# Shared expert's upward products in three single-rate passes from the second chunk on, rows split per chunk

### Which function is being tuned?

```python
x = x + attn(layernorm(x))            # gated recurrence along each sequence
x = x + xattn(ctx, layernorm(x))      # dynamic time warping: rows of ctx summed along the best path
x = x + ffn(layernorm(x))             # shared expert + one of 7 routed experts per row

def swiglu(h, w1, w2, w3):
    return silu(h @ w1.T) * (h @ w3.T) @ w2.T     # 128 -> 352 -> 128
p, sel = top1(sigmoid(clip(x @ router.T + bias)))
total  = 0.5 + p
ffn    = 0.5 / total * swiglu(x, shared) + p / total * swiglu(x, expert[sel])
```

### What was edited?

The products of `up` for chunks 1 to 7 become three single-rate passes each: high weights by high rows, low weights by high rows, high weights by low rows. Chunk 0 stays float32. For this the shared weights are split too: `PIECES` has 10 blocks as before and two more (512 and 192 columns, `sh_hi`, `sh_lo`), which are issued between steps 30, 28 and 26 of the backward walk. The rows of a chunk are split by `split_x`: an ACT cast of `xT` to `xT_hi`, then a DVE subtraction to `xT_lo`, in two buffers. It is called for chunk 1 after `up(0, 2)`, for chunk 2 after `up(1, 2)`, and for chunks 3 to 7 after `up(c, 1)` and `down_all(c - 1)` of the chunk before, a third of a chunk sooner.

```diff
--- before.py
+++ after.py
@@ -622,6 +622,8 @@
         loan = sb("loan", [P, NT, D])
         w13_hi = sb("w13_hi", [P, NE, 2 * HID], F32R)
         w13_lo = sb("w13_lo", [P, NE, 2 * HID], F32R)
+        sh_hi = sb("sh_hi", [P, 2 * HID], F32R)
+        sh_lo = sb("sh_lo", [P, 2 * HID], F32R)
 
         with ExitStack() as st:
             ROWS = [slice(0, 16), slice(16, 28), slice(28, 32)]
@@ -675,25 +677,32 @@
             splits = -(-NE * 2 * HID // CW)
             weights = {}
 
-            def block(k):
-                return slice(k * CW, min((k + 1) * CW, NE * 2 * HID))
+            def pieces(flats, wide, loads):
+
+                cuts = [slice(a, min(a + CW, loads[1] * wide)) for a in range(0, loads[1] * wide, CW)]
+                return [tuple(f[:, a] for f in flats) + (loads[0][a.start // wide], loads[0][(a.stop - 1) // wide]) for a in cuts]
+
+            PIECES = pieces((raw_flat, hi_flat, lo_flat), 2 * HID, (m_w13, NE))
+            PIECES += pieces((w13_sh, sh_hi, sh_lo), 2 * HID, ({0: m_w13[SH]}, 1))
+
+            def rest_bank(k):
+                return LOW[k % len(LOW)][:, 0:PIECES[k][0].shape[1]]
 
             def high_part(k):
 
-                a = block(k)
-                after(act, m_w13[a.start // (2 * HID)], m_w13[(a.stop - 1) // (2 * HID)])
-                weights["hi", k] = act_done(act.copy(hi_flat[:, a], raw_flat[:, a]))
-                o = LOW[k % len(LOW)][:, 0:a.stop - a.start]
-                after(pe, m_w13[a.start // (2 * HID)], m_w13[(a.stop - 1) // (2 * HID)], weights.get(("lo", k - len(LOW))))
-                pe_done(pe.matmul(o, ident[:, :], raw_flat[:, a], start=True, stop=False))
+                raw, hi, lo, m1, m2 = PIECES[k]
+                after(act, m1, m2)
+                weights["hi", k] = act_done(act.copy(hi, raw))
+                o = rest_bank(k)
+                after(pe, m1, m2, weights.get(("lo", k - len(LOW))))
+                pe_done(pe.matmul(o, ident[:, :], raw, start=True, stop=False))
                 pe.wait_ge(*weights["hi", k])
-                weights["rest", k] = pe_done(pe.matmul(o, minus_r[:, :], hi_flat[:, a], start=False, stop=True))
+                weights["rest", k] = pe_done(pe.matmul(o, minus_r[:, :], hi, start=False, stop=True))
 
             def low_part(k):
 
-                a = block(k)
                 act.wait_ge(*weights["rest", k])
-                weights["lo", k] = act_done(act.copy(lo_flat[:, a], LOW[k % len(LOW)][:, 0:a.stop - a.start]))
+                weights["lo", k] = act_done(act.copy(PIECES[k][2], rest_bank(k)))
 
             def gates(k):
 
@@ -779,6 +788,12 @@
                 after(dve, m)
                 m = dve_done(dve.scalar_tensor_tensor(junk[:, :], odd[:, :], W[:, i + 1:i + 2], dF[:, i, :], ALU.is_le, ALU.mult,
                                                       accum_out=W[:, i:i + 1]))
+                if i % 2 == 0 and 16 < i <= 30:
+                    k = splits + (30 - i) // 2
+                    if k < len(PIECES):
+                        high_part(k)
+                    if splits < k <= len(PIECES):
+                        low_part(k - 1)
                 if i == 16:
                     after(pe, m)
                     keep_busy(16)
@@ -831,6 +846,8 @@
         middle = sb("middle", [P, NT])
         reach = sb("reach", [P, NT])
         shift = sb("shift", [P, NT])
+        xT_hi = sb("xT_hi", [P, 2, CW], F32R)
+        xT_lo = sb("xT_lo", [P, 2, CW], F32R)
         XB = 12
         xs = sb("xs", [P, XB, ROW])
         h = sb("h_ffn", [P, 2, KC, CW])
@@ -923,6 +940,14 @@
             pe.matmul(o, a_hi, b_hi, start=True, stop=False, skip_group_check=True)
             pe.matmul(o, a_hi, b_lo, start=False, stop=False, skip_group_check=True)
             return pe.matmul(o, a_lo, b_hi, start=False, stop=True, skip_group_check=True)
+
+        def split_x(c):
+
+            b, a = c % 2, slice(c * CW, (c + 1) * CW)
+            after(act, old("xT", c), old("up", c - 2))
+            m = mark("xT_hi", c, act_done(act.copy(xT_hi[:, b, :], xT[:, a])))
+            after(dve, m)
+            mark("xT_lo", c, dve_done(dve.tensor_tensor(xT_lo[:, b, :], xT[:, a], xT_hi[:, b, :].bitcast(F32), ALU.subtract)))
 
         def logits(c):
 
@@ -1017,15 +1042,22 @@
         def up(c, k):
 
             j, kw = c * KC + k, KW[k]
-            xc = xT[:, c * CW:(c + 1) * CW]
+            b = c % 2
+            xc = xT_hi[:, b, :], xT_lo[:, b, :]
+            raw = xT[:, c * CW:(c + 1) * CW]
             a, u = (2 * j) % NR, (2 * j + 1) % NR
             wa = slice(k * P, k * P + kw)
             wu = slice(HID + k * P, HID + k * P + kw)
-            pe.wait_ge(*old("xT", c))
-            after(pe, m_w13[SH], free.get(("ring", a)))
-            m_a = pe_done(pe.matmul(RING[a][0:kw, :], w13_sh[:, wa], xc, start=True, stop=True))
-            after(pe, free.get(("ring", u)))
-            m_u = pe_done(pe.matmul(RING[u][0:kw, :], w13_sh[:, wu], xc, start=True, stop=True))
+            if c == 0:
+                after(pe, m_w13[SH], old("xT", c), free.get(("ring", a)))
+                m_a = pe_done(pe.matmul(RING[a][0:kw, :], w13_sh[:, wa], raw, start=True, stop=True))
+                after(pe, free.get(("ring", u)))
+                m_u = pe_done(pe.matmul(RING[u][0:kw, :], w13_sh[:, wu], raw, start=True, stop=True))
+            else:
+                after(pe, old("xT_hi", c), old("xT_lo", c), free.get(("ring", a)))
+                m_a = pe_done(three(RING[a][0:kw, :], (sh_hi[:, wa], sh_lo[:, wa]), xc))
+                after(pe, free.get(("ring", u)))
+                m_u = mark("up", c, pe_done(three(RING[u][0:kw, :], (sh_hi[:, wu], sh_lo[:, wu]), xc)))
             after(act, m_a, free.get(("g", j % 2)))
             m_g = free[("ring", a)] = act_done(act.activation(g[0:kw, j % 2, :], RING[a][0:kw, :], ACT.Silu))
             return m_u, m_g
@@ -1076,12 +1108,16 @@
                 multiply(c, 0, *last)
                 if c:
                     m_y = down_all(c - 1, m_h)
+                if 2 <= c < NC - 1:
+                    split_x(c + 1)
                 yield
                 last, m_up = m_up, up(c, 2)
                 m_mid = multiply(c, 1, *last)
                 if c >= 2:
                     finish_x3(c - 1, m_y)
                 last = m_up
+                if c < 2:
+                    split_x(c + 1)
                 yield
             finish_shared(m_mid, multiply(NC - 1, KC - 1, *last))
```

### Where does the old version spend its time?

One profiled execution on the slowest core, in us unless ns is written; L12 is line 12 of the kernel. 1 busy time (PEld: TensorE's weight loads), 2 busy tenths in 40 slices (PEclk: granted clock), 3 DMA queues, 4 the chain that ended last, 5 costly groups with the idle time before them and its releaser, 6 DMA issues.

```text
span 297.2 us, 5888 instructions
## 1 busy us (share of the span) xinstructions
PE 251.6 (85%) x1482; PEld 190.3 (64%) x1486; DVE 200.7 (68%) x827; ACT 151.5 (51%) x427; POOL 149.7 (50%) x221
## 2 busy tenths in 40 slices
PE   7877989877469107899999979999899999999992
PEld 2344777756135003456777746666899999999992
DVE  4999897691399988779858573676455555555550
ACT  2756998633679220447655441222356565565641
POOL 7697675446000000113117677764047777777777
PEclk9977999999859755999999989999999999999998
DMA  7999821122110000000012121235624535444430
GB/s 194 313 328 390 291 54 35 38 49 51 27 55 0 0 1 0 2 0 1 1 39 72 37 66 53 89 101 117 161 29 69 62 60 71 57 64 58 43 34 7
DMA packets 35664, 23.16 MB, mean 78 GB/s; under 512 B 8384, under 2 KB 32960, under 8 KB 35520
## 3 DMA queue, kind: packets, MB, share of 16 engines
q1 hardware_dynamic: 27864, 18.15, 21.7%
q0 software_dynamic: 6496, 4.24, 10.6%
q10 hardware_dynamic: 1272, 0.40, 0.6%
HBM read 14.53 MB, written 8.50 MB: 78 GB/s over the span
## 4 chain that ended last, share of the span: by engine, by line
PE 57%; DVE 17%; POOL 10%; issue 7%; DMA 4%; ACT 3%; ACTq 1%; SPq 1%; DVEq 0%; POOLq 0%
PE bank L1026 7%; PE bank L1028 7%; POOL out L1361 7%; PE bank L1014 6%; PE bank L1306 5%; PE bank L923 3%; PE bank L878 3%; PE bank L924 3%; PE bank L925 3%; PE bank L1314 3%; PE bank L366 3%; PE bank L433 3%; PE bank L669 2%; DVE R L738 2%; DMA bo<-in_b_o 2%
## 5 line engine op out<-in xcount | busy, mean ns | idle before, releaser
L1361 POOL DMA_INDIRECT out<-loan,xs x38 | 58.8, 1548 | 32.6 <-issue 17.7
L178 POOL TENSOR_TENSOR rstds<-ve,half 128x4 f32<-128x4 f32 x24 | 24.8, 1033 | 48.1 <-DVE ve L176 37.5
L1005 POOL DMA_INDIRECT routed<-pay,pos_i x32 | 31.5, 986 | 12.3 <-issue 6.4
L1030 ACT ACTIVATE loan<-bank 128x512 f32<-128x512 f32 (+1 forms) x24 | 14.2, 593 | 38.6 <-PE bank L1026 24.9
L1306 PE MATMUL bank<-w_sb,h_ffn 128*128 (+1 forms) x228 | 31.8, 275 | 1.4 <-ACT h_ffn L1336 1.4
L1345 DVE TENSOR_TENSOR loan<-bank,loan 128x352 f32<-128x352 f32 x38 | 19.9, 525 | 17.4 <-ACT loan L1325 17.4
L1306 PEld LDWEIGHTS bank<-w_sb,h_ffn 128*128 128x128 f32 (+1 forms) x228 | 28.4, 191 | 2.6 <-issue 1.9
L923 PE MATMUL bank<-w_hi,xs_hi 128*128 x76 | 27.7, 365 | 0.8 <-DVE xr L1130 0.8
L1026 PE MATMUL bank<-xT,w_sh 128*128 128x512 f32 (+1 forms) x48 | 26.2, 628 | 0.7 <-ACT xT L918 0.7
L1100 ACT CAST xs_hi<-bank 128x128 fp32r<-128x128 f32 x38 | 10.1, 267 | 31.7 <-PE bank L1306 28.5
L1104 DVE TENSOR_TENSOR xs_lo<-bank,xs_hi 128x128 fp32r<-128x128 f32 x38 | 11.0, 290 | 21.6 <-ACT xs_hi L1100 21.6
(11 more groups left out here) (229 smaller groups left out, 638.3 us busy)
## 6 DMA issues: line engine op xcount, KB each, us to landing
xs<-routed SPq DMA_DIRECT2D x38, 65.0 KB, 2.0
w_sb<-in_w SPq DMA_DIRECT2D x7, 352.0 KB, 7.8
xr<-in_x SPq DMA_DIRECT2D x8, 256.0 KB, 5.7
cn<-in_ctx SPq DMA_DIRECT2D x8, 256.0 KB, 6.1
cT<-in_ctxT SPq DMA_DIRECT2D x8, 256.0 KB, 6.1
out<-xr SPq DMA_DIRECT2D x8, 256.0 KB, 2.5
w_sb<-in_w SPq DMA_DIRECT2D x8, 192.0 KB, 9.4
dist<-d SPq DMA_DIRECT2D x7, 128.0 KB, 2.0
```

The costliest lines, as they stand in the source:

```text
L178: return pool_done(pool.tensor_tensor(rstds[:, k, s], ve[:, k, s], half[:, s], ALU.pow))
L1005: pool.indirect_dma_start(routed, bass.IndirectOffsetOnAxis(ap=pos_i[:, n:n + 1], axis=0), pay[:, n, :], None, bounds_check=TABLE - 1).the ...
L1361: pool.indirect_dma_start(out_rows, bass.IndirectOffsetOnAxis(ap=xs[:, s % XB, ROW - 1:ROW].bitcast(U32), axis=0), y[:, s % 4, :], None, b ...
```

### How fast was the old version?

| | |
|---|---|
| median of 3 runs | 299.32 us (298.58 to 299.93) |
| the profiled execution | 298.4 us, span from first to last instruction 297.2 us |
| PE busy | 251.6 us (85% of the span) |
| DVE busy | 200.7 us (68%) |
| ACT busy | 151.5 us (51%) |
| POOL busy | 149.7 us (50%) |
| mean granted clock of PE | 0.933 of full speed |

### What was predicted before the run?

Puts and the rank chain, not the full PE, were taken to set the stage's end: tile 0's transpose 3.6 us sooner, less 1.2 for a low clock, gives 2.4 us, so 296.9 us against the median; range 293.8 to 299.9.

### What happened to the run time?

The kernel now needs 0.72% less time.

The changed kernel takes 296.45 us in the median of 20 runs, the kernel before 298.70 in 20: the ratio is 0.9928, interval 0.9899 to 0.9958, or 2.2 us less (1.3 to 3.0). Forecast were 2.4 us. In two later jobs the same kernel had ratios of 0.9891 (0.9852 to 0.9930) and 0.9893 (0.9851 to 0.9936). The size agrees. The way to it agrees only in part, and that is the subject here. Every ratio here leaves out the runs that took over 1.5% more than the fastest of the same kernel; the medians are of all runs.

A forecast was written before the change was run, and what follows sets the result against it.

The forecast's parts named there:

- The passes: Upward products, chunks 1 to 7: 0.35 us less per pair, 21 pairs, 7.3 us of PE time (bounds 4.8 and 8.8).
- The weight blocks: Two more blocks beside the backward walk, covered by idle ACT and PE: cost nothing, bounds 0 and +0.5 us.
- Rank 1 sooner by 2.0 us: Stage 3 up to rank 1: 2.8 us gained, 0.6 held by DVE, 0.2 for the first subtraction; bounds 0.5 and 2.8.
- just paid: Between the ranks: four more pairs and two more subtractions, 2.8 us, against DVE's reserve of 2.79.
- The stall at 172: Rank 1 to the transpose at 174.37: two pairs gain nothing, PE idles 2.5 us in place of 1.8.
- that stays as it is: Low clock at 175 to 179 us stays unchanged; the changed pair within it saves 0.6 us in place of 0.35.
- The puts: Row puts on POOL: 2.0 us sooner plus the 1.3 us pause closing, so last put and gather 3.3 us sooner.
- PE waits for the gather: Before the transpose of tile 0: PE comes 6.1 us sooner and waits some 2.3 us for the gather.
- The low clock at tile 0, 1.2 us: After the new wait before tile 0: a low stretch costing 1.7 us, 0.5 of it on waiting time, leaving 1.2.
- B: Rival at the end of stage 3: PE sets the end, all 6.2 us comes off, 293.1 us; chance 0.10.
- D: Rival, chunk 1 to rank 1: DVE becomes the pace, slower, 301.8 us, half of that 300.6; chance 0.10.
- C: Rival before rank 1: DVE's queue takes nearly all, rank 1 0 to 0.5 us sooner, 298.4 to 298.9 us; chance 0.22.

The follow-up runs named there:

- profile 4: Changed kernel, no edit, profiled in the third job: no low clock, end 174.1 us after the start of stage 3; ratio of that job 0.9893.
- profile 1: First profile of the changed kernel, no edit: low clock 6.8 us, end 176.2 us after the start of stage 3; median 296.45 us, ratio 0.9928.
- products without the split: Changed kernel with rows split for chunks 1 and 2 only, products of chunks 3 to 7 reading those buffers: 294.87 us, ratio 0.9874.
- profiles 1 and 2: Two profiles of the unedited changed kernel, both with 6.8 us of low clock, ends 176.2 and 175.9 us after stage 3 starts; ratios 0.9928 and 0.9891.
- profile 3: Changed kernel, no edit: low clock 6.8 us, first gather landed late, end 177.4 us after the start of stage 3; ratio of that job 0.9893.
- with fillers: Changed kernel plus eight filler matmuls ahead of the transposes of chunk 7: 295.38 us, ratio 0.9880; again 295.77 us, ratio 0.9903.
- with three buffers: Changed kernel plus eight fillers, three row buffers for two, chunks 1, 6 and 7 split sooner: 295.82 us, ratio 0.9932.
- the kernel whose gathers don't wait: Changed kernel plus eight fillers, tiles gathered from a small filler table without waiting for the puts: ratio 0.9860.
- the last variant: Changed kernel with eight chunk-7 fillers, three row buffers and early split, 12 for 16 fillers in the backward walk: 296.85 us, ratio 0.9842.
- the one that splits without using it: Changed kernel with weights and rows split but every upward product left float32, low parts never read: ratio 1.0026.

### Why was the prediction right, point by point?

**The passes.** Forecast 0.35 us less per pair. That is right only where a pair follows another pair (1.72 to 1.37 or 1.40). Between other kinds it is mostly 0.25 us (1.72 to 1.47): the 0.09 for the change of kind is there for the single-rate passes, but most float32 pairs pay nothing of the sort, against which the forecast had set it off. All pairs of a stage without low clock (profile 4) leave PE busy for 80.7 us in place of 87.6; less the 1.7 us that the low clock cost before, that is some 5.2 us, where 7.3 were forecast (bounds 4.8 and 8.8). The cost of a cast (0.63) and of a subtraction (0.69) measured 0.61 and 0.69.

**The weight blocks.** Costed at nothing. PE and ACT were done with them by 109 us, 5 us ahead of the filler block. From the first backward step to stage 3 the changed kernel needs 12.3 to 12.5 us in its four profiles, the kernel before 12.0 and 12.3, and 12.4 with fillers ahead of chunk 7's transposes. The product that ends this part waits on PE for 16 fillers, and came 5.7 to 6.1 us after the first of them in either kernel. Nothing over 0.5 us can be laid to the blocks, and that was the forecast's upper bound.

**Rank 1 sooner by 2.0 us.** It was 1.32 (47.77 to 46.45), inside the bounds, and short by 0.7. At rank 0 the sum was right: 1.4 less 0.6 and 0.2 is 0.6, and rank 0 gained 0.52 us. DVE's wait there, 2.22 us before, is gone, as forecast. At the head of chunk 1, changed kernel, profile 1:

```profile
137.95 0.68 DVE L950 TENSOR_TENSOR xT_lo<-xT,xT_hi 128x512 fp32r<-128x512 f32 x1
138.09 0.60 POOL L909 TENSOR_TENSOR shift<-shift,minus 128x4 f32<-128x4 f32 x1
...
138.72 1.65 ACT L922 ACTIVATE pay<-xr,shift,rstds 128x128 f32<-128x128 f32 x4 [0.89 <-POOL shift L909]
138.73 0.47 PE L940 MATMUL bank<-xT_hi,sh_hi 128*128 128x512 f32 x1 [0.29 <-issue]
```

PE waits for the low rows, which was seen, and for the transposes of chunk 2 behind them, which was not: the normalisation of chunk 2 begins 0.45 us later by the marks than before (17.36 and 16.91), since a POOL operation of 0.20 us took 0.60 beside the subtraction. Between the ranks four faster pairs were worth 0.80 us, not 1.4. The step that failed there is "just paid", by which PE's and DVE's sums meet at rank 1. DVE still waits there for PE, for 1.52 us of the 2.79 (second row):

```profile
161.46 0.66 PE L929 MATMUL bank<-ident,pay 128*128 128x128 f32 x4 [0.28 <-ACT pay L922]
...
168.08 0.26 DVE L1018 TENSOR_TENSOR loan<-bank,picked 128x56 f32<-128x56 f32 x1 [1.52 <-PE bank L1015]
```

And without the subtractions (products without the split) rank 1 stands where it did, so DVE isn't the reason. What is missing is on PE: the four pairs gain 0.97 us and not 1.4 (0.33, 0.39 for two in a row, 0.25), and PE stops for 0.28 us ahead of the transposes of chunk 5 (first row), for the normalisation on ACT, which stands behind Silu and the tanh of routing. ACT had no place in the sum.

**The stall at 172.** That two pairs gain nothing there is right: the distance from rank 1 to the transposes is 6.80 or 6.81 us in either kernel, and the hole grew from 1.76 to 2.24 us (forecast 2.5). Wrong is "that stays as it is", said of the low clock. It lasted 6.8 us in three of four profiles and was absent in the fourth. This is the step of the prediction that failed, and it is worth 2.9 us at rank 3 and 1.8 to 2.1 at the end (profiles 1 and 2 beside 4).

**The puts.** Forecast 3.3 us sooner through a closed pause. With the low clock the last put comes 1.5 us sooner, the pause open by 1.0; without it 2.0, the pause before row 24 closed, but a new one of 0.4 us before row 13 and one of 0.1 before row 26. The 3.3 fell short by the 0.7 of rank 1 and by these. The first gather made up for it: from last put to gather it took 3.7 and 3.8 us before and 2.8 in profile 4, 3.9 to 4.3 in the others. No term of the sum stands for that, so it is luck that the gather in profile 4 comes 3.05 us sooner, near the 3.3. What goes with it is the distance of the seven stores of filler rows (`routed<-fill`) from the puts: the last of them was issued 4.6 us or more ahead of the last put wherever the gather followed after 2.8 or 2.9 us, and 1.8 to 2.2 us ahead where it took 3.9 to 4.3. They wait for the assignment of tiles behind rank 3, and so move with the clock. No run isolates this. The 2.15 us that come out of the fit in the Trainium skill (DMA: Bandwidth & Descriptors, section Anatomy of one DMA — SWDGE (gpsimd) path) for the landing of one put are under every one of these times from last put to gather; the trace decides, and the sum went by its rows.

**PE waits for the gather.** Forecast were 2.3 us: there is nothing in profiles 1 and 2 (the 0.19 us shown above is no wait for a gather), 1.55 in profile 3 for a late landing, 0.85 in profile 4, 0.75 and 0.99 with fillers, 1.6 and 1.8 with three buffers. That the puts are the bound then, is shown by the kernel whose gathers don't wait.

**The low clock at tile 0, 1.2 us.** It didn't come in any profile of the changed kernel. The sum of 2.4 came out since its term stands, by luck, for a low stretch that comes earlier: without one the first tile was forecast 3.6 us sooner and came 3.4 sooner (profile 4); with one, 2.4, and came 1.2 and 1.6 sooner (profiles 1 and 2). That the measured 2.2 us are a mean over the two cases is argued and not shown; the forecast has the amounts within 1.2 us and the place wrong. By the forecast's own signs of being wrong, "if the puts pause again, if PE has no idle time there", profiles 1 and 2 speak against its account, and profile 4 mostly for it. Of the rivals, B is excluded (with the clock up the puts hold PE back by 1.5 us), D as well, since rank 1 came sooner and not later, and C too, whose rank 1 was to come at most 0.5 us sooner.

**Left open.** The four profiles don't give the share of executions with a low clock, nor why the same hole has it or not. The mean granted clock is on record for every run, and it says a little more. In the first job six runs of the changed kernel have 0.942 on average and six with fillers 0.949, in the third 0.940 and 0.946: 2.0 and 1.6 us less lost at half clock, where a stretch of 6.8 us loses 3.4. By this estimate about half of the executions have the stretch. But the same sum gives 3.3 us on the kernel before, where both profiles show a loss of 1.7, and low stretches elsewhere differ from run to run, so it is rough. Nor is it shown that the longer hole is what doubled the stretch; it was 3.4 us in all three profiles with a hole of 1.76 us and 6.8 or nothing in all five with 2.24. And a version that is surely better than the changed kernel was not found: the medians of the variants lie within 0.6 us of it, though the profiles with fillers end at 174.2, 174.0 and 173.7 us, 1.7 to 2.5 sooner than profiles 1 and 2. But profile 4, without a low clock, ends at 174.1, and the last variant at 176.3.

### What carries over to other kernels?

When one engine is full, look at what ends its stage beside it: here less matmul time went into a hole that three other engines set, and from there into the clock. Where stages differ from execution to execution, count from the start of a stage and take several profiles of the same kernel; one pair of profiles would have said 1.2 us here, or 3.3, or nothing. A hole of 1.8 or 2.2 us was followed by a low clock in seven of eight profiles here, and a few fillers into a free bank took it away in all six profiles with them, at no cost that was measured, but the gain shows only as far as the next bound, here 32 puts at 1.28 us.

### What did the runs show of the hardware?

The clock: a hole of 2.24 us, the same to 0.02 us in five executions (the changed kernel and its products without the split), was followed by 6.8 us at 1.2 GHz in four of them and by none in the fifth; a hole of 1.76 us was followed by 3.4 us in both profiles of the kernel before and in the one that splits without using it. One stretch of 6.8 us came at the first tile, behind a wait of 1.78 us. With fillers in the hole, where at most 0.5 us was idle, none of six profiles had a low stretch there.

POOL beside DVE: a POOL operation on 128x4 elements (L909) takes 0.20 us, and 0.60 where it meets the subtraction of two SBUF operands on DVE, once in each profile of the changed kernel. The row of the kernel before has at most 0.225, and with chunk 1 split sooner (three row buffers) the first one took 0.20 again. The Trainium skill tells of this contention with DVE instructions that have two SBUF inputs (GPSIMD Engine Reference, section Specifications); the trace agrees, at 0.4 us for the one meeting.

Single-rate passes of 512 columns take 0.23 us from start to start, with 352 columns 0.16; 512 and 352 periods of 2.4 GHz are 0.213 and 0.147. A group of them costs some 0.09 us more where another kind of matmul goes before it (1.47 us for a pair in place of 1.37 to 1.40); most float32 pairs took 1.72 us in either place.
